# First layer's query and key product from f16 high and low parts instead of one f32 product

**Profiler page.** One profiled execution on the slowest core, in us unless ns is written; L12 is line 12 of the kernel. 1 busy time (PEld: TensorE's weight loads), 2 busy tenths in 40 slices (PEclk: granted clock), 3 DMA queues, 4 the chain that ended last, 5 costly groups with the idle time before them and its releaser, 6 DMA issues.

```text
span 1173.4 us, 21240 instructions
## 1 busy us (share of the span) xinstructions
PE 1013.1 (86%) x6229; PEld 683.9 (58%) x6229; DVE 864.6 (74%) x2233; ACT 676.9 (58%) x1720; POOL 613.1 (52%) x596
## 2 busy tenths in 40 slices
PE   4966798946788899899999999999977999999984
PEld 2544543424356667567667666777763668885442
DVE  4576565846487868877767899999965787775677
ACT  1623343524567766776876656766655777775332
POOL 0468464620576467555545545665632245552774
PEclk9979997977999999999999999999999999999997
DMA  9767499968355256231010101200018545553443
GB/s 343 302 202 286 88 314 308 299 228 272 60 130 126 90 114 123 53 91 46 18 56 37 37 37 37 81 32 12 2 61 269 165 122 147 145 141 95 133 120 99
DMA packets 96956, 156.00 MB, mean 133 GB/s; under 512 B 12208, under 2 KB 67248, under 8 KB 94032
## 3 DMA queue, kind: packets, MB, share of 16 engines
q1 hardware_dynamic: 77120, 115.48, 29.7%
q0 software_dynamic: 19728, 39.21, 15.0%
HBM read 104.91 MB, written 45.02 MB: 128 GB/s over the span
## 4 chain that ended last, share of the span: by engine, by line
PE 52%; DVE 13%; issue 9%; POOL 6%; ACT 6%; DMA 6%; DVEq 4%; POOLq 2%; ACTq 1%; SPq 1%
PE ps L1068 7%; PE ps L1234 5%; PE ps L1128 4%; PE ps L1081 4%; PE ps L1097 4%; PE ps L1116 3%; PE ps L1180 3%; PE ps L883 3%; PE ps L1197 3%; POOL arena L2292 2%; PE ps L1252 2%; ACT arena L1482 2%; DVEq L1941 2%; DMA arena<-z_d 1%; PE ps L1224 1%
## 5 line engine op out<-in xcount | busy, mean ns | idle before, releaser
L2299 POOL TENSOR_TENSOR arena<-arena 64x512 f32<-64x512 f32 x128 | 133.6, 1044 | 172.5 <-DVE arena L1946 168.8
L2292 POOL TENSOR_TENSOR arena<-arena 128x512 f32<-128x512 f32 x128 | 172.3, 1361 | 57.3 <-ACT arena L1459 56.0
L1068 PE MATMUL ps<-arena 128*128 128x512 f16 x768 | 178.4, 383 | 0.0
L2337 POOL DMA_INDIRECT wvo<-xn_d,idx x79 | 75.7, 958 | 113.8 <-PE ps L1224 97.6
L1482 ACT ACTIVATE arena<-arena 128x192 f32<-128x192 f32 x256 | 112.9, 443 | 37.2 <-DVEq L1941 37.1
L1068 PEld LDWEIGHTS ps<-arena 128*128 128x128 f16 x768 | 75.5, 99 | 92.2 <-issue 3.5
L1458 ACT ACTIVATE arena<-ps 64x512 f32<-64x512 f32 x128 | 76.0, 593 | 65.3 <-DVE arena L1918 60.9
L1924 DVE TENSOR_TENSOR arena<-arena 128x512 f32<-128x512 f32 x128 | 95.6, 787 | 17.0 <-POOL arena L2292 17.0
L1097 PE MATMUL ps<-arena 128*128 128x192 f32 x512 | 98.2, 336 | 9.8 <-DVE arena L1924 8.0
L1081 PE MATMUL ps<-wvo,arena 128*128 128x512 f16 x384 | 94.7, 383 | 10.5 <-issue 6.9
L1128 PE MATMUL ps<-wvo,arena 128*128 128x256 f16 x768 | 97.1, 279 | 6.2 <-DVE arena L1958 3.3
(11 more groups left out here) (293 smaller groups left out, 2186.5 us busy)
## 6 DMA issues: line engine op xcount, KB each, us to landing
arena<-wqk_d SPq DMA_DIRECT2D x16, 1024.0 KB, 5.3
arena<-in_wgu SPq DMA_DIRECT2D x32, 384.0 KB, 7.9
y_d<-wvo SPq DMA_DIRECT2D x79, 128.0 KB, 2.4
z_d<-wvo SPq DMA_DIRECT2D x8, 1024.0 KB, 4.2
z_d<-wvo SPq DMA_DIRECT2D x2, 4096.0 KB, 26.9
arena<-in_wdn SPq DMA_DIRECT2D x32, 192.0 KB, 11.3
arena<-z_d SPq DMA_DIRECT2D x12, 512.0 KB, 4.5
arena<-z_d POOLq DMA_DIRECT2D x12, 512.0 KB, 7.9
```

What stands on the lines that cost most here:

```text
L1068: last = pe.matmul(ps[s][:, :], wqk[gg][:, s * DC + c, w, hh * DH:(hh + 1) * DH], hx[bb][:, :, x, c * P:(c + 1) * P], start=(c == 0 and w ...
L2292: nc.gpsimd.tensor_tensor(qk_s[:, s], qk_s[:, s], sin, ALU.mult).then_inc(sin_done, 1)
L2299: nc.gpsimd.tensor_tensor(pm[u][rows, at:at + SEQ].rearrange("p (t n) -> p t n", t=TPB), pp[u][rows, :, at:at + P], ri[rows].unsqueeze(2). ...
```

**Starting point.**

| | before |
|---|---|
| time, median of 3 runs | 1206.88 us (1204.22 to 1206.88) |
| span of the profiled execution, first to last instruction | 1173.4 us |
| TensorE busy | 1013.1 us (86%) |
| VectorE busy | 864.6 us (74%) |
| ScalarE busy | 676.9 us (58%) |
| GpSimd busy | 613.1 us (52%) |
| mean granted TensorE clock | 0.953 |
| `wqkv0` product in the whole chain that ended last (L883) | 3% |

**Task.**

```python
xn = _layernorm(x, axis=-1)                       # x: (4, 512, 256)
q  = (xn @ W_q.T).reshape(B, S, 16, 16)
kv = (xn @ W_kv.T).reshape(B, S, 16, 16)
qf, kvf = fft(q), fft(kv)                         # over the last axis
qf, kvf = qf / norm(qf), kvf / norm(kvf)          # a common factor of q or kv drops out here
kvf = cumsum(kvf, axis=1)
s = ifft(qf * kvf).real.reshape(B, S, D) @ W_o.T
logits = xn @ router_w.T                          # top 8 of 64 experts, from the same xn
...
```

**Change tried.** The f32 weights `wqkv0` are replaced by two f16 parts, a high one (256 times the weight, rounded to f16) and a low one (what is left over). ScalarE writes the high part out of PSUM in stage 0, VectorE the low part. In stage 1 the transposed rows get the same two parts in `xnT16`: ScalarE writes the high part (16 times the row) in a second pass over the same PSUM bank, VectorE the low part in a new helper `low_rows`. TensorE makes six f16 products of 128 x 512 per tile (high-high, high-low, low-high, for each of two halves of the contraction) in place of two f32 products. The router product stays in f32. The products come out 4096 times as large, a factor that the unit length takes away. Two semaphores late in the kernel, `counted_rd` and `tables_done`, are folded into `chosen`, since two new ones are needed.

```diff
-        wqkv0 = R1.take(P, DC, 2 * D)
+        wqkv0 = R1.take(P, DC, 2, 2 * D, dt=F16)
+        xnT16 = R1.take(P, 2, 2, D, dt=F16)
...
 # TensorE
             def front(t, u):
                 free(pe, xnT_rd, t)
+                free(pe, xnT_lo, t)
...
             def back_(t, u):
...
                 free(pe, qkv_rd, t)
+                done(pe, xnT_lo, t)
                 for c in range(DC):
-                    last = pe.matmul(ps[2 + u][:, :], xnT[:, u, c], wqkv0[:, c, :], start=(c == 0), stop=(c == DC - 1))
+                    for x, w in PARTS:          # PARTS = ((0, 0), (0, 1), (1, 0))
+                        last = pe.matmul(ps[2 + u][:, :], xnT16[:, u, x, c * P:(c + 1) * P], wqkv0[:, c, w],
+                                         start=(c == 0 and x == w), stop=(c == DC - 1 and x == 1))
...
 # ScalarE
+            act.wait_ge(w0_mm, 1)
+            for m in range(DC):
+                nc.scalar.activation(wqkv0[:, m, 0], ps[m][:, :], ACT.Copy, scale=UP_W).then_inc(w0_hi, 1)
             stage_end(act, 0)
...
-                nc.scalar.activation(flat(xnT[:, u]), ps[u][:, 0:D], ACT.Copy).then_inc(xnT_rd, 1)
+                nc.scalar.activation(flat(xnT[:, u]), ps[u][:, 0:D], ACT.Copy)
+                nc.scalar.activation(xnT16[:, u, 0], ps[u][:, 0:D], ACT.Copy, scale=UP_X).then_inc(xnT_rd, 1)
...
 # VectorE
-                nc.vector.tensor_copy(wqkv0[:, m, :], ps[m][:, :])
+                dve.wait_ge(w0_hi, m + 1)
+                nc.vector.scalar_tensor_tensor(wqkv0[:, m, 1], ps[m][:, :], UP_W, wqkv0[:, m, 0], ALU.mult, ALU.subtract)
...
+            def low_rows(t):
+                done(dve, xnT_rd, t)
+                free(dve, qkv_ps, t)
+                nc.vector.scalar_tensor_tensor(xnT16[:, t % 2, 1], ps[t % 2][:, 0:D], UP_X, xnT16[:, t % 2, 0], ALU.mult, ALU.subtract)\
+                    .then_inc(xnT_lo, 1)
...
+            low_rows(0)
+            low_rows(1)
             front(0)
             for t in range(NT):
+                if t + 2 < NT:
+                    low_rows(t + 2)
                 if t + 1 < NT:
                     front(t + 1)
                 back_(t)
```

More of the change, by code:

```diff
@@ L233, in free @@
                 eng.wait_ge(self.s[u], 16 * self.n // self.buffers * (t - u) + 16 * self.n)
-        consts_in, w0_in, w1_in, w0_mm = (sem(n) for n in ("consts_in", "w0_in", "w1_in", "w0_mm"))
+        consts_in, w0_in, w1_in, w0_mm, w0_hi = (sem(n) for n in ("consts_in", "w0_in", "w1_in", "w0_mm", "w0_hi"))
         lora_mm, lora_add, hi_done, lo_done, wqk_out = (sem(n) for n in ("lora_mm", "lora_add", "hi_done", "lo_done", "wqk_out"))
@@ L245, in build @@
         xnT_rd = loop_sem("xnT_rd", "act")
+        xnT_lo = loop_sem("xnT_lo", "dve")
         qkv_ps = loop_sem("qkv_ps", "pe")
@@ L289, in build @@
         kept = [sem(f"kept{b}") for b in range(NB)]
-        chosen, counted, counted_rd, tables_done = (sem(n) for n in ("chosen", "counted", "counted_rd", "tables_done"))
+        chosen, counted = sem("chosen"), sem("counted")
         tabs_in = sem("tabs_in")
@@ L814, in _ @@
                 if h == NH - 2:
-                    sp.wait_ge(tables_done, 1)
+                    sp.wait_ge(chosen, 3)
                     sp.wait_ge(ffn_in, 16)
@@ L1164, in _ @@
                     if h == T0 + 4:
-                        pe.wait_ge(counted_rd, 1)
+                        pe.wait_ge(chosen, 2)
                     values(h // GH + 1, h % GH)
@@ L1994, in counts_out @@
                 nc.vector.tensor_copy(flat(cnt[0]), ps[2][:, NT * E1:2 * NT * E1])
-                dve.drain().then_inc(counted_rd, 1)
+                dve.drain().then_inc(chosen, 1)
             def chunk(c):
@@ L2078, in tables @@
                 if k == 12 + NCHUNK:
-                    nc.vector.tensor_copy(idx1[:, :], idxf).then_inc(tables_done, 1)
+                    nc.vector.tensor_copy(idx1[:, :], idxf).then_inc(chosen, 1)
             def aside(h):
```

**Estimate beforehand.** TensorE was taken to bound stage 1 at 2.38 us a tile, falling to 2.00; 15 x 0.38 = 5.7 us, less some 0.4 and perhaps 0.5, left about 4.8 us off 1206.88, giving 1202.0 us, range 1198.0 to 1206.5.

**Outcome.** The edit hardly moved the run time (-0.41%).

| | before | after |
|---|---|---|
| time, median of 20 runs each | 1201.28 us (1197.19 to 1207.22) | 1196.30 us (1191.82 to 1205.88) |
| ratio after / before, 95% interval | | 0.9959 (0.994 to 0.9977) |
| span of the profiled execution | 1173.4 us | 1195.1 us |
| VectorE busy | 864.6 us | 869.0 us |
| ScalarE busy | 676.9 us | 682.0 us |

The kernel is 0.41% faster, 4.9 us of 1201.28; the interval stands for 2.8 to 7.2 us. Seventeen more runs of the kernel before were added to the three that the prediction had, and its median fell from 1206.88 to 1201.28 us.

A forecast was written before the change was run, and what follows sets the result against it.

The forecast's parts named there:

- the first term of the sum: Whole kernel: the time before the change, 1206.88 us as median of three runs, from which 4.8 us were taken.
- The gain at the end of the stage: Stage 1: 15 tiles x 0.38 = 5.7 us, less some 0.4 and perhaps 0.5 us, leaves about 4.8 us.
- TensorE binds the stage: Stage 1 before: waits stay on TensorE, 0.22 us transposes, 0.39 router and 1.77 f32 product, 2.38 us a tile.
- The six products: Stage 1, TensorE: six f16 products of 128x512 at 0.232 us each cost 1.39 us in place of 1.77 us.
- The tile's period: Stage 1 after the change: 2.00 us a tile, 0.38 us less than before, whichever of TensorE and VectorE sets it.
- VectorE would be under TensorE: Stage 1: VectorE's tile becomes 1.49 + 0.42 = 1.91 us with the low part, just under TensorE's 2.00 us.
- the first tile gives nothing: Stage 1 start: normalized tile 2 waits 4.02 us for a store, there only at 29.9 us; 15 tiles gain.
- the sum put aside for them: Stage 1: perhaps 0.5 us lost where early tiles still wait for stores.
- VectorE's wait for the high part of the weights: Ahead of stage 1's loop: VectorE waits for ScalarE's high part of the weights, some 0.4 us lost.
- The sum at the end of the stage: Stage 1: about 4.8 us left of 5.7 us after the losses ahead of the loop and at stores.
- the gain reaches the end: Stages behind stage 1 start when it ends, so about 4.8 us reach the end, with noise from expert weight transfers.
- The forecast way to slower: Stage 1: parts do not overlap, 3.56 us a tile, 18 us more, about 1225 us; slower had chance 0.07.

**Why the time fell as forecast, and why the forecast range still missed it.**

The main cause is the shorter product on TensorE in the first layer's projection stage. Six f16 products of 128x512 took 1.29 us a tile where two f32 products took 1.77 us; the tile, one of 16, fell from 2.38 to 1.91 us, and the next stage began 5.7 to 6.7 us earlier in two pairs of traces, one of the kernel before and one of the changed kernel in each. With all of the added work in place and the f32 product put back, a tile took 2.38 us again and the kernel's time was that of the kernel before, ratio 1.0000 (0.9965 to 1.0035). The change as a whole has 0.9959 (0.994 to 0.9977).

The step that failed is the first term of the sum, the time of the kernel before, and not the gain. The prediction took 4.8 us off 1206.88 us, the median of three runs of the kernel before, and gave 1202.0 us with a range from 1198.0 to 1206.5. Twenty runs of the kernel before have a median of 1201.28 us and reach from 1197.19 to 1207.22, so the three had come out at the top of that spread, all between 1204 and 1207. The measured 1196.30 us is 4.98 us below 1201.28, but below the range; the same 4.8 us taken off 1201.28 would have given 1196.5 us. Three runs that agreed within 2.7 us were read as if they fixed the median that closely; the range left 4.0 us below 1202.0 for everything, and the start alone was 5.6 us high. That executions differ was to be seen: the profiled one had a span of 1173.4 us, some 30 us under the times. Why the three came out high is not shown; of the other 17 executions three took 1204.22 us or more, of another 23 nine.

That 4.8 us were forecast and 4.9 us measured is partly luck. The gain at the end of the stage was put too low (4.8 us for 5.7 to 6.7), and the measured gain of the whole kernel is only known to lie between 2.8 and 7.2 us.

Point by point:

- That TensorE binds the stage before the change held: from the third tile on the chain goes from product to product without a wait, in the kernel before and with the added work beside the f32 product.
- The six products were mis-sized, at 1.39 us, from a busy time divided by a count elsewhere in the kernel (178.4 / 768 = 0.232 us). In a row they took 1.29 / 6 = 0.215 us each, at a granted clock of 1.00. The division counts the end of each row of products as busy, when the next instruction has already begun: elsewhere in the kernel before, twelve such products in a row counted 2.75 us as busy, but the next instruction began after 2.59 us, 0.216 us each. Over 14 tiles the error is 14 x 0.10 = 1.4 us. The Trainium skill, "TensorE: Matmul & The Clock Gate", section "Wait — 56ns, not 53.3ns?", gives 215.7 ns from start to start at 512 columns and 2.4 GHz; this case's trace agrees with 215 ns. For the old product, the Trainium skill's "FP8 and Floating Point Precision", section "TensorE Precision Notes", has true f32 as four passes; here one f32 product took 1.77 / 2 = 0.885 us, 4.1 times the f16 one, which agrees.
- The tile's period was put at 2.00 us by TensorE, with VectorE at 1.91 us just under it; it came out at 1.91 us, by TensorE. That VectorE would be under TensorE held, with more room than was said: where it does not wait, its instructions of a tile follow each other in 1.75 to 1.86 us, and when four of the six products were left out, in about 1.74 us.
- That the first tile gives nothing held: the third tile's normalizing waits for a store to land, until 29.30 us before and 29.32 us after. What the prediction did not have is TensorE's clock, granted at 0.50 there, at which the first product took 3.52 us before and 2.56 us after; the clock rose later in the changed kernel, and the second tile gained 0.1 us alone, so 14 tiles gained and not 15. In the changed kernel's second trace later waits for stores, in the chain up to 37.5 us, left the stage's end 0.5 us later than in its first, about the sum put aside for them.
- VectorE's wait for the high part of the weights was put at 0.4 us. The first tile's normalizing began at 24.41 us in place of 23.75 in the first traces, 0.66 us later, but at 23.65 in place of 23.92 in the second, so no cost of it can be read; the wait for the store at 29.3 us covers it in any case.
- The sum at the end of the stage, 4.8 us, was too small: 6.69 and 5.67 us were measured. For the first pair, 14 x (2.38 - 1.91) = 6.6 us accounts for it.
- That the gain reaches the end held within the noise: 4.9 us in the ratio (2.8 to 7.2). In the second pair of traces, both from one chip, the lead of the changed kernel was 5.67 us at the stage's end, 5.3 us at the first gather of expert rows, 2.8 us behind the expert stage and 7.6 us at the end. The ratio's interval does not tell whether a microsecond or two of the stage's gain is lost on the way.
- The forecast way to slower, the added steps in a row on each tile and so 3.56 us a tile, did not occur: with all of them in place beside the f32 product, the period stayed at 2.38 us, and in the changed kernel it was 1.91 us.

**What to carry to other kernels.**

When one engine sets a loop's period, price the shorter work by the start-to-start time of the same instruction in a dense run, and then look at how near the next limits are. Here VectorE's own work let a tile take 1.74 us in place of 1.91, and waits for the stores of the normalized rows kept the mean at 1.92 us even with four of the six products left out. That brought 0.8 to 1.3 us at the end of the stage and nothing in the time (ratio 0.9959 both times). A forecast of an absolute time needs the spread of the baseline as much as the gain; with executions that lie 10 us apart, three runs do not fix a median to within 5 us, and the span of one profiled execution does not either. To compare traces of two kernels, follow the same instruction through both, and take a second trace of the old kernel before explaining where a lead was lost.

**What the runs showed of the hardware that was not expected.**

- One execution of the unchanged kernel had a span of 1173.4 us, another 1201.2 us, with the same instructions. Of the difference about 6 us arose in the expert stage (its last scatter at 247.29 and 253.25 us), and 21.8 us in a stretch at the end that took 89.4 us in one and 111.2 us in the other. There ScalarE waited up to 7.6 us at a time for something that the profile does not name, and TensorE for 11.9 us in all, and the granted TensorE clock of the stretch was 0.84 in place of 0.93. The cause stays open.
- After an idle time of 3.53 us TensorE's first tile ran at a granted clock of 0.50 (26 to 30 us of the span), and its f32 products took 3.52 us in place of the later 1.77.
- With TensorE's work in a tile cut to an estimated 1.04 us (0.22 + 0.39 + 2 x 0.215), two limits took turns: stores of the normalized rows, 2.40 to 3.40 us each in the chain, and VectorE's 1.74 us per tile. The mean tile stayed at 1.92 us.
